# The product of state and C in a selective scan, on VectorE in place of GpSimd

### Which function is being tuned?

```python
def step(state, inp):
    d, b, c, u = inp
    dA = jnp.exp(d[..., None] * A)
    state = state * dA + (d * u)[..., None] * b[:, None, :]
    y = jnp.einsum('bdn,bn->bd', state, c)
    return (state, y)
state0 = jnp.zeros((Bsz, d_inner, d_state), x.dtype)
_, ys = jax.lax.scan(step, state0, (dt_t, B_t, C_t, u_t))
y = jnp.moveaxis(ys, 0, 2)
y = y + D[None, :, None] * x
```

### What does the change do?

The product of state and C is moved from GpSimd's stream to VectorE's, directly ahead of the sum of the same block; its waits, its operands and the semaphore that it raises stay the same. The products of the last state move from `end_gpsimd` to `end_vector` in the same way.

```diff
     def scan_gpsimd(self, pool, n, s, use, e):
         if isinstance(n, int) and n == 0:
             pool.wait_ge(self.zeroed, 2 + self.past["zeroed"])
-        else:
-            self.weigh(pool, n, 1 - s, e)
         pool.wait_ge(*loads((self.bc0_loaded, self.bc1_loaded), self.past, ("bc0_loaded", "bc1_loaded"), s, use))
         if not (isinstance(n, int) and n == 0):
             pool.wait_ge(self.scan_ready, n * 2 + (e - 1) + self.past["scan_ready"])
         pool.tensor_tensor(self.fed[e][:, :], self.du[:, e, :], self.bc[s][:, 0, :], ALU.mult).then_inc(self.fed_ready, 1)
 
-    def weigh(self, pool, n, s, e):
-
-        pool.wait_ge(self.scan_ready, n * 2 + (e - 1) + self.past["scan_ready"])
-        pool.wait_ge(self.y_added, n * 2 + (e - 1) + self.past["y_added"])
-        pool.tensor_tensor(self.state[e][:, :], self.state[e][:, :], self.bc[s][:, 1, :],
-                           ALU.mult).then_inc(self.weighed_ready, 1)
+    def weigh(self, dve, n, s, e):
+
+        dve.wait_ge(self.scan_ready, n * 2 + (e - 1) + self.past["scan_ready"])
+        dve.wait_ge(self.y_added, n * 2 + (e - 1) + self.past["y_added"])
+        dve.tensor_tensor(self.state[e][:, :], self.state[e][:, :], self.bc[s][:, 1, :],
+                          ALU.mult).then_inc(self.weighed_ready, 1)
 
     def scan_vector(self, dve, n, s, use, e):
         if not (isinstance(n, int) and n == 0):
+            self.weigh(dve, n, 1 - s, e)
             self.sum_up(dve, n, e)
             dve.wait_ge(self.y_added, n * 2 + (e + 1) + self.past["y_added"])
...
     def end_gpsimd(self, pool):
-        for e in range(self.EC):
-            self.weigh(pool, self.STATES, (self.STATES - 1) % 2, e)
+        pass
 
     def end_vector(self, dve):
         for e in range(self.EC):
+            self.weigh(dve, self.STATES, (self.STATES - 1) % 2, e)
             self.sum_up(dve, self.STATES, e)
```

### Where does the old version spend its time?

The page is one execution under the profiler, slowest core; times in us unless marked ns, Lnnn a source line. Parts: engine busy times, 40 slices in busy tenths (PEclk is TensorE's granted clock), DMA queues, the critical chain, the costliest instruction groups (busy, mean ns, idle before and its releaser), DMA issues.

```text
span 1903.5 us, 21812 instructions
## 1 busy us (share of the span) xinstructions
PE 1532.0 (80%) x6984; PEld 1146.4 (60%) x6984; DVE 1240.9 (65%) x1751; ACT 697.6 (37%) x1379; POOL 700.6 (37%) x388
## 2 busy tenths in 40 slices
PE   6777977889889898774877888888888767999775
PEld 4443556666666666543656767666676556888542
DVE  3662649888888888752673486888887744333444
ACT  2015155444444444223223424333442323333243
POOL 1000036455554555221540253555545125555100
PEclk8987988877878778766987787999998768999878
DMA  2000021100101101001211010111111034544000
GB/s 63 1 15 3 1 67 31 61 30 31 61 30 59 32 30 55 0 25 39 79 42 67 9 67 33 66 66 38 61 66 58 11 77 115 114 113 110 5 6 17
DMA packets 36488, 88.23 MB, mean 46 GB/s; under 512 B 4485, under 2 KB 14613, under 8 KB 36103
## 3 DMA queue, kind: packets, MB, share of 16 engines
q1 hardware_dynamic: 36447, 87.70, 15.8%
HBM read 85.12 MB, written 2.56 MB: 46 GB/s over the span
## 4 chain that ended last, share of the span: by engine, by line
PE 58%; DVE 19%; issue 12%; DMA 6%; ACT 3%; POOL 1%; DVEq 0%; SPq 0%; ACTq 0%; POOLq 0%
PE bank L1305 7%; PE bank L769 6%; PE bank L760 6%; PE bank L836 5%; PE bank L1322 4%; DMA arena<-in_l1e_w_dram 4%; PE bank L797 4%; PE bank L825 3%; PE bank L811 3%; DVE arena L975 3%; PE bank L783 3%; PE bank L778 2%; PE bank L1788 2%; PE bank L1756 2%; DVE arena L544 2%
## 5 line engine op out<-in xcount | busy, mean ns | idle before, releaser
L537 DVE TENSOR_TENSOR_SCAN arena<-arena 128x1024 f32<-128x1024 f32 x64 | 196.8, 3076 | 18.7 <-POOL arena L522 15.5
L528 POOL TENSOR_TENSOR arena<-arena 128x1024 f32<-128x1024 f32 x64 | 193.0, 3016 | 39.4 <-DVE arena L537 39.4
L522 POOL TENSOR_TENSOR arena<-arena 128x1024 f32<-128x1024 f32 x64 | 179.4, 2803 | 72.7 <-DMA arena<-s_bc_dram 72.7
L836 PE MATMUL bank<-arena 128*128 128x512 f32 x256 | 140.0, 664 | 54.7 <-DVE arena L1015 48.5
L811 PE MATMUL bank<-ident,arena 128*128 128x128 f32 x448 | 95.8, 388 | 80.4 <-DVE arena L975 79.3
L1052 POOL TENSOR_TENSOR w_low<-arena,w_high 128x512 fp32r<-128x512 f32 (+1 forms) x32 | 60.1, 1879 | 269.7 <-ACT w_high L847 269.7
L975 DVE TENSOR_SCALAR arena<-arena 128x256 f32<-128x256 f32 (+1 forms) x256 | 139.5, 587 | 4.6
L1305 PE MATMUL bank<-h_high,w_high 128*128 128x512 f32 x272 | 111.7, 411 | 28.5 <-POOL w_low L1479 28.5
L1064 POOL TENSOR_TENSOR squares<-arena 128x512 f32<-128x512 f32 x64 | 65.4, 1040 | 187.9 <-ACT arena L868 174.2
L811 PEld LDWEIGHTS bank<-ident,arena 128*128 128x128 f32 x448 | 77.8, 201 | 90.8 <-DVE arena L975 90.2
L825 PEld LDWEIGHTS bank<-arena 128*128 128x128 f32 x896 | 122.0, 219 | 14.4 <-issue 14.4
(11 more groups left out here) (269 smaller groups left out, 3891.3 us busy)
## 6 DMA issues: line engine op xcount, KB each, us to landing
arena<-s_bc_dram SPq DMA_DIRECT2D x32, 1024.0 KB, 6.0
arena<-l2e_share_dram SPq DMA_DIRECT2D x25, 512.0 KB
arena<-in_l2e_w_dram SPq DMA_DIRECT2D x25, 256.0 KB, 5.7
arena<-in_l_w_dram SPq DMA_DIRECT2D x16, 384.0 KB, 5.9
arena<-l1e_share_dram SPq DMA_DIRECT2D x9, 512.0 KB
arena<-in_l_w_dram SPq DMA_DIRECT2D x16, 256.0 KB, 5.9
arena<-in_l_w_dram SPq DMA_DIRECT2D x32, 128.0 KB, 2.1
arena<-in_l2e_w_dram SPq DMA_DIRECT2D x25, 128.0 KB, 5.9
```

The source lines that it names most:

```text
L522: pool.tensor_tensor(self.fed[e][:, :], self.du[:, e, :], self.bc[s][:, 0, :], ALU.mult).then_inc(self.fed_ready, 1)
L528: pool.tensor_tensor(self.state[e][:, :], self.state[e][:, :], self.bc[s][:, 1, :], ALU.mult).then_inc(self.weighed_ready, 1)
L537: dve.tensor_tensor_scan(self.state[e][:, :], self.decay[e][:, :, :].rearrange("p b l -> p (b l)"), self.fed[e][:, :], 0.0, ALU.mult, ALU. ...
L836: pe.matmul(c.bank[6 + f][:, :], self.wo[s][:, f * P:(f + 1) * P], self.mix[:, half(t)], start=True, stop=True).then_inc(self.back_ready, 1)
```

### What were the times without the change?

| | before |
|---|---|
| median of 3 runs | 1891.23 us (1881.46 to 1899.94) |
| the profiled execution, span | 1903.5 us |
| TensorE busy | 1532.0 us, 80% |
| VectorE busy | 1240.9 us, 65% |
| ScalarE busy | 697.6 us, 37% |
| GpSimd busy | 700.6 us, 37% |
| chain that ended last, by engine | PE 58%, DVE 19%, issue 12%, DMA 6% |

### Did it help?

Change in run time: +1.9%.

The changed kernel takes 1925.14 us (median of 4 runs, 1912.03 to 1928.69), where the kernel before, run beside it, takes 1886.35 us (median of 4): ratio 1.0186, 95% interval 1.0127 to 1.0245, so slower by 1.3 to 2.5%. The profiled execution has a span of 1923.9 us against 1903.5. The two spans differ by 20.4 us and the two medians by 38.8, as the profiled execution of the kernel before was a long one: its span lies above all four timed ones.

What follows compares the result with a forecast made beforehand. It took the kernel to be bound, where the change acts, by a loop through VectorE and TensorE, VectorE taking turns with GpSimd; +70 us (second attention) and -17 (first) gave +53, hence 1940 us, range 1900 to 1965.

Steps and rivals of the forecast that it cites:

- the turn-taking in the second attention: Second attention: two-input SBUF operations of VectorE and GpSimd run one after the other, and who waits gets the next turn.
- +70 for the second attention: Second attention: +4.7 us a head from blocks 0 and 1, taken 15 times, makes the kernel 70 us slower.
- -17 for the first: First attention: -1.1 us a head, taken 15 times, makes the kernel 17 us faster.
- Second attention, block 0, turns product, split, sum, feed, recurrence: +3.5 us.: Second attention, block 0: in this order of turns the recurrence ends 3.5 us later, all counting as TensorE waits.
- Block 1's +1.22: Second attention, block 1: VectorE's product adds 1.22 us a head, uncontended, ahead of the row maxima.
- First attention, -1.1 us a head: First attention: normalising operations lose one GpSimd product's wait, 2.35 us, while block 1 adds 1.22: -1.1 us a head.
- In the first attention VectorE's idle time of 2.27 us takes up block 0's longer row.: First attention, block 0: the recurrence's 1.4 us later end falls into 2.27 us that VectorE had idle.
- The way to "not slower", about 1886 us,: Both attentions: VectorE keeps its turn (+37 us), normalising operations lose the whole stall (-42); chance of within 1% 0.13.
- "A higher clock may come back for a few us": TensorE: being idle more, it may get a higher clock back for a few us.
- "The first and last heads about cancel": First and last heads: their effects about cancel, so nothing was added to the sum for them.

### Why was the prediction right on the sum, and where its terms missed?

The main cause of the measured outcome: VectorE and GpSimd run their two-input operations in SBUF one at a time and hand over after each. So in the second attention the product on VectorE did not just cost its own 1.22 us. It also let GpSimd's feed of the other channel block (the product of delta, u and B) in ahead of the recurrence whose result TensorE waits behind. With the product moved in the second attention alone the kernel took 1956.1 us against 1891.1 before; with that feed held back behind the recurrence as well, 1928.2 us. So of 65 us, 28 are the feed's turn. The other 37 are put down to the two products that VectorE now makes in each head (15 times 2.44 us is 37), which no run shows by itself. In the first attention the same move is a gain, since VectorE's normalising operations, for which TensorE waits, stand behind one GpSimd operation in place of two (2.60 in place of 4.67 us): with the product moved there alone the kernel took 1857.1 us, 34 less than before. The whole change took 1.0186 times the time of before, and the two ratios, 1.0359 and 0.9835, multiply to 1.0188.

Point by point:

- The forecast was 1940 us (1900 to 1965), measured 1925.1; the loss was given as 53 us and is 39 (1925.1 less 1886.4). The 1940 started from the 1891.2 us of the runs known then. The direction and the turn-taking in the second attention held. Both large terms erred to the slow side: +70 for the second attention measured 44 to 65, and -17 for the first -32 to -34. The range was wide enough for both.
- **Second attention, block 0, turns product, split, sum, feed, recurrence: +3.5 us.** (The split is GpSimd's work on a weight matrix.) It held to the order: the trace has them in this order, and from the first of them to the copy behind it is 8.2 us where it was 5.0, 3.3 more. TensorE's wait behind it grew by the same 3.28 (3.59 to 6.87). Block 1's +1.22 came as +1.26 (from its first operation to the end of its recurrence and the start of the row maxima 4.72 in place of 3.46 us). A head at a high granted clock went from 26.4 to 30.8 us, +4.4 where 4.7 was forecast.
- **"15 times: +70": too much, by how much stays open.** It took one head of the trace for all. Before, 9 of the 14 whole heads took about 26 us at a clock of 0.93 to 1.00, but four took 31.4 to 33.3 us at 0.79 to 0.84. In one of these VectorE stood 6.20 us waiting for TensorE's transposes, so a later VectorE costs less there: 33.26 against 34.47 us in a head of the same kind after. The stretch took 464.3 us after, and 465.3 with the product moved in the second attention alone; the code of before took 419.9, 403.3 and 416.6 us in three profiled executions, with different clocks in their heads. That is 44 to 62 us. By the times of the whole kernel, with the second attention's product alone moved, it is 65 (51 to 84), in which +70 would fit.
- **First attention, -1.1 us a head: this step failed in size.** It was 2.1 a head (503.1 to 471.3 us over 15). Taken off the timelines of one head each: the normalising operations 4.67 to 2.60, -2.07 (forecast -2.35); block 1's group +1.26 (forecast +1.22); the row maxima -0.86, which was not in the sum; and from the normalising operations to the copy of the mixed values 13.4 us before, 13.8 in heads at a clock of 0.79 and 12.3 in heads at 0.89 (5 and 9 of 14), in the mean about -0.5, not in the sum either. With the product moved in the first attention alone and GpSimd's feed of block 0 made twice there, one GpSimd operation was back beside the normalising ones, and the gain was gone (1898.3 us, 2.35 us more a head). The prediction spoke of two-input operations; the normalising ones have one input tensor in SBUF and stand too (2.42 and 2.33 us in place of 0.35).
- **In the first attention VectorE's idle time of 2.27 us takes up block 0's longer row.** It held in heads at a clock of 0.79, where VectorE still idled 1.40 us ahead of the copy; in heads at 0.89 it idled none, and TensorE waited 1.94 us for the copy.
- **The way to "not slower", about 1886 us,** had two halves. VectorE did not keep its turn through its row of operations, as the feed came in between; and the normalising operations lost 2.07 us and not the whole 4.0, as the feed still stood beside them.
- **"A higher clock may come back for a few us"** was put on the wrong side. The clock rose in the first attention, where TensorE now waits 1.95 in place of 4.02 us ahead of the transposes (0.80 in nearly all heads before, 0.89 in nine of 14 after, about 1.5 us a head between these two kinds). The shorter wait alone does not make the difference: heads at 0.79 after have it too (1.94 us). In the second attention its waits grew, and the low level is seen behind one of them: from 1316 to 1320 us TensorE was busy and at 1.00 (2.4 GHz), then it waited 6.87 us for VectorE's copy, and from 1324 to 1328 us the granted clock was 0.50 (1.2 GHz).
- **"The first and last heads about cancel"** left out a small term. The part between the attentions is 7.0 us longer in the trace after. Of this, 2.5 us are the two last products, which VectorE now makes behind the last output sum before the next layer may begin (from the start of that sum to the end of the last addition 5.5 in place of 3.0 us). The rest is not told apart from the scatter: over the profiled executions of six kernels this part took 288.7 to 298.1 us. At the end of the second attention nothing of it is seen (385.0 to 384.4 us).

The Trainium skill, "SBUF — State Buffer", section "Who interferes with whom", states that the pair of ports that the two engines share is an exclusive lock, and that a VectorE instruction with two SBUF inputs contends with a GpSimd instruction that reads SBUF. The traces agree: in the second attention of the changed kernel the sum, 1.22 us alone, takes 2.71 beside GpSimd's split, and the recurrence, 2.29 us alone, takes 4.31 beside the feed; VectorE's sums with one input in PSUM take 0.69 us, as at 1301.81 us in the trace of before, while a GpSimd product of 2.36 us runs beside them unhindered.

The Trainium skill, "GPSIMD Engine Reference", section "Elementwise — side-by-side cycle accounting", gives the time of a two-input add of 2048 elements on GpSimd as 1.96 times that on VectorE. The traces agree, at 1024 elements: the product takes 2.35 us on GpSimd and 1.22 on VectorE, 1.93 times. What the move saves in busy time is thus real, and in the second attention it was worth nothing, since VectorE is the engine that TensorE waits for.

What the clock did is seen beside TensorE's waits only; no run held all else still, so that the one causes the other is not shown. The Trainium skill, "TensorE: Matmul & The Clock Gate", section "What's actually happening", says that the throttled state is the default and that activity releases it; the windows here agree in the order of events (0.50 behind a wait of 6.87 us, 1.00 in the busy stretch ahead of it).

### What carries over to other kernels?

Where two engines take turns, write down the order of turns of both for the new program before costing it: an operation that is moved out of one engine's row lets that engine's next operation come up earlier, and it may take the turn just ahead of the one that the critical chain needs; one wait that holds a not urgent operation back can be worth nearly as much as a move (here 28 us, against 34 gained in the first attention). Judge a move stage by stage (here -1.7% of the kernel's time from one attention and +3.6% from the other, in one and the same edit; moved in the first attention alone, the product makes the kernel faster), and multiply a loss per head only by the heads in which that engine is the one waited for. Look at heads at both levels of the granted clock before choosing the row to multiply.

### What did the runs show of the hardware?

- The hand-over is after every single operation: who waits gets the next one, even against an engine that has its next operation ready within 0.03 to 0.05 us of the end of the last. In the first attention two normalising operations of 0.35 us each waited for one GpSimd operation each, 2.42 us the longest, rather than both behind the first.
- A two-input operation of 2 elements a partition waits for the whole of GpSimd's operation, as a large one does: 1.02 us in place of 0.16 behind one of GpSimd's squares (1.02 us each).
- The same program has heads of 26 and of 33 us in one execution, with granted clocks of 0.94 and 0.79, and a stretch of 16 heads with the same code took 403.3 and 419.9 us in two executions.
